# Two units of a scan stage spread from their parts, and the work of its last third put in another order

## The chip, the cores and the metric

The kernel runs on all eight cores of one Trainium2 chip. Each core works on two of the batch's sixteen sequences, alone: no core waits for another. A core has a TensorE (PE, matmuls), a VectorE (DVE), a ScalarE (ACT), a GpSimd (POOL) and a SyncE (SP), which issues DMAs; each runs its own list of instructions in the order of that list and waits on semaphores. The metric is the device time of the slowest core in microseconds, as the median of several timed runs.

## The reference

The input x has shape (16, 750, 64): sequences, positions, channels. Three layers of a selective state space model come first, with the mean of position pairs taken between them, so that their lengths are 750, 375 and 187. One layer is:

```python
A = -jnp.exp(A_log)                                       # 64 channels x 64 states
dbc = jnp.einsum('ble,ce->blc', x, W_dbc)
delta, Bm, Cm = jnp.split(dbc, [DT_RANK, DT_RANK + N_STATE], axis=-1)
delta = jax.nn.softplus(jnp.einsum('blr,er->ble', delta, W_dt) + b_dt)
dA = jnp.exp(delta[..., None] * A)                        # b, l, channel, state
dBx = (delta * x)[..., None] * Bm[:, :, None, :]
_, hs = jax.lax.associative_scan(combine, (dA, dBx), axis=1)   # h[l] = dA[l] h[l-1] + dBx[l]
y = jnp.einsum('blen,bln->ble', hs, Cm)
return y + Dp * x
```

Four attention and feed-forward layers follow on the 187 positions that are left. The change doesn't touch them.

## The kernel before

**Units and groups.** For one sequence and one layer there are 64 channels times 64 states of recurrences. A unit is what one instruction can hold: 128 partitions (two channels with their 64 states) by up to 750 columns. In the first layer a unit is one pair of channels (a segment of 750); in the second it holds two segments of 375, in the third four of 187. A group is one layer of one sequence. Six groups follow each other on a core: units 0 to 31 and 32 to 63 (first layer, sequence h = 0 and 1), 64 to 79 and 80 to 95 (second), 96 to 103 and 104 to 111 (third). They are called groups 0 to 5 here, `ALL[0]` to `ALL[5]` in the code. Groups 4 and 5 have 8 units each; what the text calls the last group is the work from unit 104 on.

**A unit's way.** TensorE spreads one row of delta (per channel) over the 64 partitions of its states, and likewise one row of delta times x: a matmul of a 0/1 selector with the stack, into PSUM (`spread_delta`, `spread_dx`, both through `spread`, L386). The stack holds three bf16 parts of each float32 row (upper, middle, low) on partitions 0 to 31, 32 to 63 and 64 to 95; one matmul over all 96 rows adds the parts up again. DMAs on SP's queue put the parts there from the tile `part` (`load_stack`, L315 and L319), six or twelve for a group. ScalarE makes the decay from the spread of delta, exp(A times it), in place in PSUM (L625). VectorE multiplies the other spread by B (`product`, L666) and scans (L683). GpSimd weighs the state with C (L284). TensorE sums the 64 states of a channel (`add_units`, L460) into the bank ysum, which was opened by `start_sums` (L445) with D times x.

**Units on GpSimd.** For every fourth unit from `POOL_FROM` to `POOL_UNTIL` GpSimd makes the product (L752), from a row of delta times x that DMAs spread over the partitions (`load_rows`, L339) out of a copy in DRAM (`store_rows`, L303). TensorE makes no second spread for these units.

**The next group's input.** While a group runs, the inputs of the next one are prepared, at steps j within the group that the table `steps` names. TensorE projects (`project_raw` L366, `project_bc` L375); ScalarE makes the softplus from it (L539 to L548) and copies B and C; VectorE forms delta (`form_delta`, L701) and delta times x (L705), then the remainder after the upper part (`leave`, L710) and the low part (`take_low`, L714); ScalarE takes the upper and the middle part (L558, L562). In groups 1 to 4 the four VectorE instructions stand in the list ahead of `scan(u)` of that step: at units 40, 72, 88 and 99. `TAKE_LAST` says at which step the last group's input, the sums of the group before it, is copied.

**What sets the order.** Each engine has one loop over the units, and every step in it calls its helpers in a fixed order. Tables of numbers set the rest: `GAPS` and `BUSY_SPREADS` say how many matmuls without use (`add_zeros` L468, and L382) stand at a unit, `POOL_LEAD` how far GpSimd's products go ahead, `added_until` which unit's sums TensorE must have added at a step. SP's list is sorted by due times. A ring of four state tiles and three product tiles ties the engines together.

## Time and profile before

| what | value |
|---|---|
| median of 3 timed runs | 449.54 us (449.26 to 449.6) |
| the profiled execution | 450.38 us |
| its span, on core 6, the slowest | 448.4 us (cores: 445.3 to 448.4) |
| TensorE busy | 392.6 us, 88% |
| VectorE busy | 345.9 us, 77% |
| GpSimd busy | 246.6 us, 55% |
| TensorE's weight loads | 206.1 us, 46% |
| ScalarE busy | 201.2 us, 45% |

The span is from the first to the last instruction of one core, and the metric is a little over a microsecond longer. A share of busy time is a mean over two stages with different limits: the scan stage takes the first 293 us, the layers of attention the rest. TensorE's share holds the matmuls without use. In a timeline each row gives the start in the span, the duration, the line and what was read and written; the brackets at its end give how long the engine had sat idle and who released it.

### The profile page before, as it was taken

Reading aid. Unit: us, or ns where it says so; the run is one execution under the profiler, and the core shown is the slowest. Engines: PE = TensorE matmul, PEld = TensorE weight load, DVE = VectorE, ACT = ScalarE, POOL = GpSimd, SP = SyncE. Lnnn points to the kernel's source line nnn. Section 1 sums busy time; section 2 is a strip of 40 time slices with the busy share of each in tenths; the row PEclk is TensorE's granted clock in tenths of the full one; section 3 lists DMA queues with packets and bytes.
Section 4 is the critical chain, followed back from the end, with each engine's and each line's share of the span. In section 5 each row is a group of like instructions: output and inputs, shape, how many; then the busy total and the mean of one; then the engine's idle time right before and its main releaser. Section 6 shows DMA issues by size and latency. Waiting matters only on the chain. (4 is left out here: it accounts for less than half of the span.)

```text
span 448.4 us, 7485 instructions; the slowest of 8 cores (445.3 to 448.4 us)
## 1 busy us (share of the span) xinstructions
PE 392.6 (88%) x2878; PEld 206.1 (46%) x2878; DVE 345.9 (77%) x460; ACT 201.2 (45%) x433; POOL 246.6 (55%) x174
## 2 busy tenths in 40 slices
PE   8978888889989898999989958979978878998896
PEld 3622233333433344555555635546545525665463
DVE  5899999998999999999999868944745504453643
ACT  5534434335433344644454734435635305454451
POOL 2779999998699999788978774710010100001000
PEclk9998999999999999999999988999999997999999
DMA  6499771100151120027004030000000092000000
GB/s 185 94 249 289 237 212 34 40 30 1 35 139 34 35 55 16 8 52 115 0 16 74 5 46 3 0 2 1 1 1 1 1 138 66 3 2 1 1 0 10
DMA packets 14833, 25.07 MB, mean 56 GB/s; under 512 B 3046, under 2 KB 10958, under 8 KB 14798
## 3 DMA queue, kind: packets, MB, share of 16 engines
q1 hardware_dynamic: 14798, 24.59, 22.9%
q8 instruction: 23, 0.38, 0.4%
q14 instruction: 12, 0.10, 0.1%
HBM read 20.65 MB, written 1.92 MB: 50 GB/s over the span
## 5 line engine op out<-in xcount | busy, mean ns | idle before, releaser
L284 POOL TENSOR_TENSOR ssm_weighed<-ssm_state,ssm_c_rep 128x750 f32<-128x750 f32 (+1 forms) x111 | 190.6, 1733 | 40.7 <-DVE ssm_state L683 40.2
L625 ACT ACTIVATE work<-work,a_neg 128x750 f32<-128x750 f32 (+2 forms) x192 | 108.1, 598 | 138.6 <-PE work L386 135.1
L683 DVE TENSOR_TENSOR_SCAN ssm_state<-work,ssm_dbx 128x750 f32<-128x750 f32 (+1 forms) x87 | 146.7, 1708 | 1.4 <-ACT work L625 1.2
L386 PE MATMUL work<-ssm_stack,ssm_weights 128*128 128x512 bf16 (+6 forms) x525 | 91.0, 286 | 23.8 <-DVE ssm_state L683 10.8
L460 PE MATMUL ysum<-ssm_weighed,ssm_weights 128*32 128x187 f32 (+1 forms) x640 | 93.0, 405 | 0.4 <-POOL ssm_weighed L284 0.3
L666 DVE TENSOR_TENSOR ssm_dbx<-work,ssm_b_rep 128x750 f32<-128x750 f32 (+1 forms) x87 | 79.7, 917 | 8.6 <-PE work L386 7.3
L386 PEld LDWEIGHTS work<-ssm_stack,ssm_weights 128*128 128x128 bf16 x525 | 39.9, 99 | 67.8 <-DVE ssm_state L683 27.7
L460 PEld LDWEIGHTS ysum<-ssm_weighed,ssm_weights 128*32 128x32 f32 x640 | 32.6, 110 | 39.0 <-issue 29.3
L752 POOL TENSOR_TENSOR ssm_pool_dbx<-ssm_rows_in,ssm_b_rep 128x750 f32<-128x750 f32 (+1 forms) x25 | 43.6, 1743 | 2.0 <-DMA ssm_rows_in<-dx_rows 2.0
L683 DVE TENSOR_TENSOR_SCAN ssm_state<-work,ssm_pool_dbx 128x750 f32<-128x750 f32 (+1 forms) x25 | 42.8, 1710 | 1.7 <-ACT work L625 1.6
L468 PE MATMUL ysum<-ssm_idle 128*64 128x256 bf16 (+1 forms) x318 | 42.4, 266 | 0.0
L468 PEld LDWEIGHTS ysum<-ssm_idle 128*64 128x64 bf16 x318 | 27.5, 110 | 24.3 <-issue 24.3
L1438 ACT ACTIVATE post_g<-banks,post_weights 128x374 f32<-128x374 f32 x50 | 27.7, 572 | 22.5 <-PE banks L1349 13.0
L1528 DVE TENSOR_TENSOR post_weighed<-post_g,banks 128x374 f32<-128x374 f32 x48 | 23.6, 541 | 16.7 <-PE banks L1371 11.7
L1330 POOL CAST post_b_parts<-post_weights 96x128 bf16<-96x128 f32 x4 | 1.1, 287 | 55.9 <-DVE hidden L1531 55.9
L1326 POOL MEMSET post_parts<- 96x192 f32 x3 | 0.8, 254 | 55.7 <-DVE hidden L1533 53.3
L1576 PE MATMUL banks<-post_weights 128*128 128x512 bf16 x92 | 25.3, 380 | 0.0
L382 PE MATMUL work<-ssm_idle 128*128 128x256 bf16 x96 | 18.7, 277 | 6.7 <-DVE ssm_state L683 4.3
L1220 DVE TENSOR_REDUCE post_top<-banks 128x2 f32<-128x374 f32 (+1 forms) x18 | 8.1, 479 | 18.4 <-PE banks L1068 15.8
L1184 ACT ACTIVATE post_prob<-banks,post_top 128x187 f32<-128x187 f32 x30 | 12.1, 425 | 19.3 <-DVE post_top L1220 19.3
L1362 PE MATMUL banks<-post_weighed,post_weights 128*64 128x187 f32 x192 | 19.7, 334 | 0.0
L1357 PE MATMUL banks<-apart,post_weights 128*128 128x374 f32 x56 | 19.6, 490 | 0.2
(177 smaller groups left out, 370.7 us busy)
## 6 DMA issues: line engine op xcount, KB each, us to landing
ssm_rows_in<-dx_rows SPq DMA_DIRECT2D x44, 187.5 KB, 4.4
post_weights<-post_w SPq DMA_DIRECT2D x5, 957.5 KB, 10.9
post_weights<-post_w SPq DMA_DIRECT2D x3, 957.0 KB, 9.6
skew<-padded SPq DMA_DIRECT2D x3, 376.0 KB, 8.8
ssm_stack<-ssm_part SPq DMA_DIRECT2D x12, 93.8 KB, 3.2
ssm_rows_in<-dx_rows SPq DMA_DIRECT2D x12, 93.5 KB, 3.6
shifted<-skew SPq DMA_DIRECT2D x6, 184.1 KB
ssm_weights<-ssm_w SPq DMA_DIRECT2D x1, 995.0 KB, 8.9
```

The costliest lines, as they stand in the source:

```text
L284: return eng.tensor_tensor(segments(weighed[u % PAST][:, 0:gr.width], gr), segments(state[u % RING][:, 0:gr.width], gr), repeated(c_rep, g ...
L386: mm = pe.matmul(work[:, at + s * gr.L + a + first:at + s * gr.L + b], selector[:, 128 * (k % 16):128 * (k % 16) + 128], stack[gr.i % 2][k ...
L460: mm = pe.matmul(strip(gr, k), weights[:, YSEL + 62 - 2 * (k % 16):YSEL + 94 - 2 * (k % 16)], cols[half], start=False, stop=done)
L468: pe.matmul(y_sum[gr.own, gr.i % 2, 0:min(SPARE, gr.kept)], idle[:, 0:64], idle[:, 0:min(SPARE, gr.kept)], start=False, stop=False)
L625: op = act.activation(later, later, ACT.Exp, scale=a_neg[:, PAIRS * gr.layer + k:PAIRS * gr.layer + k + 1])
L666: dve.tensor_tensor(segments(dbx[n % 3][:, 0:gr.width], gr), segments(work[:, SPREAD:SPREAD + gr.width], gr), repeated(b_rep, gr), ALU.mul ...
L683: dve.tensor_tensor_scan(state[u % RING][:, 0:gr.width], work[:, at:at + gr.width], source[:, 0:gr.width], 0.0, ALU.mult, ALU.add).then_in ...
L752: pool.tensor_tensor(segments(pool_dbx[n % 3][:, 0:gr.width], gr), segments(rows_in[n % ROWS_IN][:, 0:gr.width], gr), repeated(b_rep, gr), ...
L1362: mm = pe.matmul(self.y[own(h)], w(L + "w2", self.order[u] * 64, 64), both(g, h), start=start, stop=stop)
L1438: act.activation(dst, src, self.func, bias=w(L + "b1", self.order[u], 1)).then_inc(self.activated.sem, 1)
L1528: dve.tensor_tensor(post.weighed[b % 4][:, :], post.g[self.shared + b][:, :], self.weight[(b // self.per) % 3], ALU.mult).then_inc(self.we ...
L1576: pe.matmul(self.banks[:, bank, :], self.ident_b[:, :], self.w("selector").bitcast(BF16)[:, 0:BANK_COLS], start=True, stop=True)
```

## The change

**The last group's first two units are spread from `part`.** `DIRECT_LAST = 2`: for units 104 and 105 TensorE doesn't read the stack but the three parts where they lie, with three matmuls of 32 rows each that add up in PSUM (`spread_parts`). The selector gets ones in rows 96 to 127 too. Units 106 on use the stack as before, and units 106 and 107 now ask for it.

**Units on GpSimd.** The first is unit 6 (before 10), which gets a lead of 3; the last is unit 102 (before 106). The last group therefore has none, and its store to DRAM and its loads of rows are gone.

**Order.** In VectorE's loop the four preparing instructions stand behind `scan(u)`. The sums of groups 1, 2 and 3 are opened at units 36, 67 and 83, ahead of the additions there, and no longer in `add_units` a unit later. For the last group, `TAKE_LAST` goes from step 1 to 2, raw and softplus from 2 to 3, the projection of B and C from 2 to 3 and their copy from 4 to 5; at unit 96 TensorE has to have added one unit less. The tables of fillers have other numbers: none at units 4, 37 and 38, others at 42, 74, 90 and 100. The first group's sums are opened at unit 3 (before 2).

```diff
-POOL_FROM = 10
+POOL_FROM = 6
...
+DIRECT_LAST = 2
...
+        self.direct = DIRECT_LAST if i == len(GROUPS) - 1 else 0
...
-GAPS.update({4: 4, 5: 6})
-GAPS.update({ALL[i].start + j: times for i, j, times in ((1, 9, 22), (2, 9, 26), (3, 9, 16), (4, 4, 14))})
-
-START_AT = 2
-POOL_UNTIL = ALL[5].start + 4
+GAPS.update({5: 6, ALL[1].start + 5: 0, ALL[1].start + 6: 0})
+GAPS.update({ALL[i].start + 10: times for i, times in ((1, 14), (2, 14), (3, 10))})
+
+BETWEEN = {ALL[4].start + 4: 12}
+
+START_AT = 3
+POOL_UNTIL = ALL[5].start
...
-TAKE_LAST = 1
+TAKE_LAST = 2
 
 
 def added_until(u):
 
-    return max(u - LAG(u), HURRY - 1 if u >= HURRY else 0)
+    return max(u - LAG(u), HURRY - 2 if u == HURRY else HURRY - 1 if u > HURRY else 0)
+
+
+SUMS_AT = {ALL[1].start + 4: ALL[1], ALL[2].start + 3: ALL[2], ALL[3].start + 3: ALL[3]}
...
-POOL_LEAD = {u: 3 if u >= ALL[5].start else RING + 1 for u in POOL_UNITS}
+POOL_LEAD = {u: RING + 1 if u > POOL_FROM else 3 for u in POOL_UNITS}
...
-        return {"take": TAKE_LAST, "project": TAKE_LAST, "raw": 2, "soft": 2, "form": 3, "left": 3, "low": 3, "high": 4, "middle": 4,
-                "project_bc": [(2, 0), (2, 1)], "take_bc": [(4, 0), (4, 1)]}
+        return {"take": TAKE_LAST, "project": TAKE_LAST, "raw": 3, "soft": 3, "form": 3, "left": 3, "low": 3, "high": 4, "middle": 4,
+                "project_bc": [(3, 0), (3, 1)], "take_bc": [(5, 0), (5, 1)]}
...
-                    due += [(stored, 0, store_rows, (gr,)), (ready + 1, 0, load_stack, (gr,))]
+                    due += [(stored, 0, store_rows, (gr,))] if any(PLACE[u][0] is gr for u in POOL_UNITS) else []
+                    due += [(ready + 1, 0, load_stack, (gr,))]
...
+                def spread_parts(u, t, at):
+
+                    gr, j = PLACE[u]
+                    for s in range(3):
+                        wait_part(pe, gr, s)
+                    for n, k in enumerate(gr.pairs(j)):
+                        base = (gr.own, gr.other)[t].start + 32 * (k // 16)
+                        for a, b in bank_pieces(at + n * gr.L, gr.L):
+                            first = 1 if t == 0 and gr.segs > 1 and a == 0 else 0
+                            for s in range(3):
+                                mm = pe.matmul(work[:, at + n * gr.L + a + first:at + n * gr.L + b],
+                                               selector[base:base + 32, 128 * (k % 16):128 * (k % 16) + 128],
+                                               mirrored(gr, 1 + s)[base:base + 32, a + first:b], start=s == 0, stop=s == 2)
+                    return mm
...
+                    if j < gr.direct:
+                        return
+                    if j < 2 or DIRECT <= u < DIRECT + 2 or gr.direct and j < gr.direct + 2:
...
-                    spread(u, 0, DECAY[u % 2]).then_inc(delta_ready, 1)
+                    spread_it = spread_parts if PLACE[u][1] < PLACE[u][0].direct else spread
+                    spread_it(u, 0, DECAY[u % 2]).then_inc(delta_ready, 1)
...
-                    if us[0] == gr.start and gr.i:
+                    if us[0] == gr.start and gr.i > 3:
...
+                    add_zeros(BETWEEN.get(u, 0))
                     following = u + 2 if not on_pool(u + 2) else u + 3
                     if not on_pool(u + 1) and following < total:
                         spread_dx(following)
                     if u == START_AT:
                         start_sums(first)
+                    if u in SUMS_AT:
+                        start_sums(SUMS_AT[u])
...
+                    if u >= DIRECT:
+                        scan(u)
                     after = groups[gr.i + 1] if 0 < gr.i < last - 1 else None
                     for step, prepare in (("form", form_delta), ("left", leave), ("low", take_low)) if after is not None else ():
                         if j == steps(after)[step]:
                             prepare(after)
-                    if u >= DIRECT:
-                        scan(u)
...
-    for r in range(96):
+    for r in range(128):
```

VectorE in group 1, around the preparation of group 2's input. Rows of L683 are scans (the order lists them under another operation's name), rows of L666 products; the tiles' last digit is the buffer. Before:

```order
L683 SCALAR_TENSOR_TENSOR ssm_state3<-work,ssm_dbx1 128x750
L666 TENSOR_TENSOR ssm_dbx0<-work,ssm_b_rep1 128x750
L701 TENSOR_TENSOR ssm_formed<-ssm_formed,ssm_soft 64x375
L705 TENSOR_TENSOR ssm_formed<-ssm_formed,x1 64x375
L710 TENSOR_TENSOR ssm_left<-ssm_formed 128x375
L714 TENSOR_TENSOR ssm_part<-ssm_left 128x375
L683 SCALAR_TENSOR_TENSOR ssm_state0<-work,ssm_dbx2 128x750
L683 SCALAR_TENSOR_TENSOR ssm_state1<-work,ssm_dbx0 128x750
```

After, where the scan is L715, the product L698 and the four preparing instructions are L733 to L746:

```order
L698 TENSOR_TENSOR ssm_dbx2<-work,ssm_b_rep1 128x750
L715 SCALAR_TENSOR_TENSOR ssm_state0<-work,ssm_dbx1 128x750
L733 TENSOR_TENSOR ssm_formed<-ssm_formed,ssm_soft 64x375
L737 TENSOR_TENSOR ssm_formed<-ssm_formed,x1 64x375
L742 TENSOR_TENSOR ssm_left<-ssm_formed 128x375
L746 TENSOR_TENSOR ssm_part<-ssm_left 128x375
L715 SCALAR_TENSOR_TENSOR ssm_state1<-work,ssm_dbx2 128x750
L698 TENSOR_TENSOR ssm_dbx0<-work,ssm_b_rep1 128x750
```

The scan into state0, unit 40's, has moved ahead of the four; behind them stands the scan of unit 41.

TensorE from unit 36 to unit 38, where L386 (L396 after) is a spread, L382 (L392) and L468 (L497) are fillers, L460 (L489) an addition, L445 (L474) the opening of the sums and L366 (L376) a projection. Before:

```order
L386 MATMUL work<-ssm_stack11,ssm_weights 128x238
L382 MATMUL work<-ssm_idle 128x256 x2
L386 MATMUL work<-ssm_stack10,ssm_weights 128x512
L386 MATMUL work<-ssm_stack10,ssm_weights 128x238
L445 MATMUL ysum<-x0,ssm_weights 64x375 x2
L460 MATMUL ysum<-ssm_weighed4,ssm_weights 32x375
L460 MATMUL ysum<-ssm_weighed5,ssm_weights 32x375
L460 MATMUL ysum<-ssm_weighed4,ssm_weights 32x375
L460 MATMUL ysum<-ssm_weighed5,ssm_weights 32x375
L366 MATMUL ysum<-x1,ssm_weights 64x375
L468 MATMUL ysum<-ssm_idle 64x256 x4
L386 MATMUL work<-ssm_stack11,ssm_weights 128x512
```

After:

```order
L396 MATMUL work<-ssm_stack11,ssm_weights 128x512
L396 MATMUL work<-ssm_stack11,ssm_weights 128x238
L474 MATMUL ysum<-x0,ssm_weights 64x375 x2
L392 MATMUL work<-ssm_idle 128x256 x2
L396 MATMUL work<-ssm_stack10,ssm_weights 128x512
L396 MATMUL work<-ssm_stack10,ssm_weights 128x238
L489 MATMUL ysum<-ssm_weighed4,ssm_weights 32x375
L489 MATMUL ysum<-ssm_weighed5,ssm_weights 32x375
L489 MATMUL ysum<-ssm_weighed4,ssm_weights 32x375
L489 MATMUL ysum<-ssm_weighed5,ssm_weights 32x375
L376 MATMUL ysum<-x1,ssm_weights 64x375
L396 MATMUL work<-ssm_stack11,ssm_weights 128x512
```

The two matmuls that open the sums now stand behind the second of the two spreads at unit 36, ahead of unit 38's spread with its fillers, and the four fillers behind the projection are gone.

TensorE at the entry into the last group, where the rows with ssm_stack1 belong to units 104 on. Before:

```order
L386 MATMUL work<-ssm_stack00,ssm_weights 128x186
L386 MATMUL work<-ssm_stack01,ssm_weights 128x186
L386 MATMUL work<-ssm_stack00,ssm_weights 128x137
L386 MATMUL work<-ssm_stack00,ssm_weights 128x49
L386 MATMUL work<-ssm_stack01,ssm_weights 128x186
L386 MATMUL work<-ssm_stack10,ssm_weights 128x187 x2
L386 MATMUL work<-ssm_stack10,ssm_weights 128x138
L386 MATMUL work<-ssm_stack10,ssm_weights 128x49
L386 MATMUL work<-ssm_stack10,ssm_weights 128x187
L460 MATMUL ysum<-ssm_weighed1,ssm_weights 32x187 x4
L468 MATMUL ysum<-ssm_idle 64x187 x4
L386 MATMUL work<-ssm_stack10,ssm_weights 128x186 x2
```

After, where L411 is the spread from the parts:

```order
L396 MATMUL work<-ssm_stack00,ssm_weights 128x186
L396 MATMUL work<-ssm_stack01,ssm_weights 128x186
L396 MATMUL work<-ssm_stack00,ssm_weights 128x137
L396 MATMUL work<-ssm_stack00,ssm_weights 128x49
L396 MATMUL work<-ssm_stack01,ssm_weights 128x186
L411 MATMUL work<-ssm_part,ssm_weights 128x187 x6
L411 MATMUL work<-ssm_part,ssm_weights 128x138 x3
L411 MATMUL work<-ssm_part,ssm_weights 128x49 x3
L411 MATMUL work<-ssm_part,ssm_weights 128x187 x3
L489 MATMUL ysum<-ssm_weighed1,ssm_weights 32x187 x4
L497 MATMUL ysum<-ssm_idle 64x187 x4
L411 MATMUL work<-ssm_part,ssm_weights 128x186 x6
```

The same place in the row is taken by spreads of fifteen matmuls in place of five, which read ssm_part; the addition behind the first of them and its fillers stand as before.

## Rows read from the trace of the kernel before

**Rows 1.** The page's part 2: VectorE's busy tenths in 40 slices of the span.

```profile
DVE  5899999998999999999999868944745504453643
```

**Rows 2.** VectorE's timeline, middle of group 1: start, duration (us), line, operation.

```profile
132.52 3.35 DVE L683 TENSOR_TENSOR_SCAN ssm_state<-work,ssm_dbx 128x750 f32<-128x750 f32 x2
135.78 0.92 DVE L666 TENSOR_TENSOR ssm_dbx<-work,ssm_b_rep 128x750 f32<-128x750 f32 x1
136.61 1.71 DVE L683 TENSOR_TENSOR_SCAN ssm_state<-work,ssm_pool_dbx 128x750 f32<-128x750 f32 x1
```

**Rows 3.** VectorE's timeline at the entry into the last group; brackets: idle, releaser.

```profile
246.35 3.33 DVE L683 TENSOR_TENSOR_SCAN ssm_state<-work,ssm_dbx 128x748 f32<-128x748 f32 x2
...
252.15 1.72 DVE L683 TENSOR_TENSOR_SCAN ssm_state<-work,ssm_pool_dbx 128x748 f32<-128x748 f32 x1 [1.64 <-ACT work L625]
...
269.41 0.94 DVE L666 TENSOR_TENSOR ssm_dbx<-work,ssm_b_rep 128x748 f32<-128x748 f32 x1 [4.04 <-PE work L386]
...
275.80 1.72 DVE L683 TENSOR_TENSOR_SCAN ssm_state<-work,ssm_dbx 128x748 f32<-128x748 f32 x1 [0.31 <-ACT work L625]
```

**Rows 4.** TensorE's timeline in the same stretch.

```profile
268.52 0.79 PE L386 MATMUL work<-ssm_stack,ssm_weights 128*128 128x187 bf16 x5 [4.71 <-DMA ssm_stack<-ssm_part]
...
278.83 0.83 PE L460 MATMUL ysum<-ssm_weighed,ssm_weights 128*32 128x187 f32 x8
...
283.14 0.83 PE L386 MATMUL work<-ssm_stack,ssm_weights 128*128 128x186 bf16 x10
```

**Rows 5.** SyncE's timeline: issuing of the last group's stack.

```profile
260.91 7.54 SPq L319 DMA_DIRECT2D ssm_stack<-ssm_part  x12
```

**Rows 6.** VectorE's timeline at the preparations of groups 2, 3 and 4.

```profile
111.27 1.50 DVE L701 TENSOR_TENSOR ssm_formed<-ssm_formed,ssm_soft 64x375 f32<-64x375 f32 x1
112.90 0.54 DVE L705 TENSOR_TENSOR ssm_formed<-ssm_formed,x 64x375 f32<-64x375 f32 x1
...
114.53 3.32 DVE L683 TENSOR_TENSOR_SCAN ssm_state<-work,ssm_dbx 128x750 f32<-128x750 f32 x2
...
187.62 0.69 DVE L701 TENSOR_TENSOR ssm_formed<-ssm_formed,ssm_soft 64x375 f32<-64x375 f32 x1 [0.68 <-ACT ssm_soft L548]
...
225.98 1.25 DVE L701 TENSOR_TENSOR ssm_formed<-ssm_formed,ssm_soft 64x187 f32<-64x187 f32 x1
227.37 0.35 DVE L705 TENSOR_TENSOR ssm_formed<-ssm_formed,x 64x187 f32<-64x187 f32 x1
...
228.41 1.71 DVE L683 TENSOR_TENSOR_SCAN ssm_state<-work,ssm_dbx 128x750 f32<-128x750 f32 x1
```

**Rows 7.** GpSimd's timeline beside the first and the third of them.

```profile
110.56 1.81 POOL L284 TENSOR_TENSOR ssm_weighed<-ssm_state,ssm_c_rep 128x750 f32<-128x750 f32 x1 [1.26 <-DVE ssm_state L683]
...
118.15 1.79 POOL L752 TENSOR_TENSOR ssm_pool_dbx<-ssm_rows_in,ssm_b_rep 128x750 f32<-128x750 f32 x1
...
223.71 3.32 POOL L284 TENSOR_TENSOR ssm_weighed<-ssm_state,ssm_c_rep 128x750 f32<-128x750 f32 x2
```

**Rows 8.** VectorE's timeline: the product of unit 40.

```profile
107.85 0.94 DVE L666 TENSOR_TENSOR ssm_dbx<-work,ssm_b_rep 128x750 f32<-128x750 f32 x1 [1.71 <-PE work L386]
```

**Rows 9.** TensorE's timeline ahead of that product.

```profile
102.13 0.39 PE L382 MATMUL work<-ssm_idle 128*128 128x256 bf16 x2 [0.96 <-DVE ssm_state L683]
...
102.77 1.53 PE L445 MATMUL ysum<-x,ssm_weights 64*64 64x375 f32 x4
...
106.44 0.62 PE L468 MATMUL ysum<-ssm_idle 128*64 128x256 bf16 x4
```

**Rows 10.** GpSimd's timeline: the weighing of unit 4.

```profile
28.47 1.79 POOL L284 TENSOR_TENSOR ssm_weighed<-ssm_state,ssm_c_rep 128x750 f32<-128x750 f32 x1 [2.21 <-DVE ssm_state L683]
```

**Rows 11.** Tile ssm_rows_in, 19.1 to 20.4 us: issues (count, ns, when), landing.

```profile
L339 SPq DMA_DIRECT2D ssm_rows_in<-dx_rows x2: 594/600/605, 19.2 to 19.8; - x2
...
DMA to landing us min/median/max: 3.5/4.3/5.2
```

**Rows 12.** VectorE's timeline: the scan of unit 9.

```profile
39.11 1.72 DVE L683 TENSOR_TENSOR_SCAN ssm_state<-work,ssm_dbx 128x750 f32<-128x750 f32 x1 [0.90 <-ACT work L625]
```

4 lines of the change are left out of this document (2 added, 2 removed).

## The prediction

> **What bounds the kernel now.** I read the page's busy tenths first. VectorE (DVE) stands at 8 or 9 from the second slice to the 26th, but for a 6 in the 24th, and drops behind it [rows 1]: the scan stage has one bound, DVE, and what follows is a chain that the change doesn't touch. Then DVE's timeline in the middle of the stage, for the step of a unit: two scans in a row start 1.63 us apart, and a product ahead of a scan adds 0.83 [rows 2]. Four units with three products make 9.0 us, and nothing but DVE's own order holds them up there. So each microsecond that DVE waits, or spends on something else, is one of the stage. Third, the places where DVE does not keep this step: the entry into the last group, where it waits 4.04 us for a spread [rows 3]; the preparations of a next group's input, one each in groups 1 to 4 [rows 6]; and single waits, of which the 1.71 us ahead of unit 40's product are the largest in group 1 [rows 8].
>
> For the entry I followed the wait to its end: TensorE (PE) waits 4.71 us for the stack's DMAs [rows 4], and SyncE issues twelve of them in 7.54 us from 260.91 on [rows 5]. For the preparations I laid GpSimd's (POOL's) timeline beside DVE's, because the first of the four instructions takes 1.50 us in one group and 0.69 in the next, with the same shape [rows 6].
>
> **Unit 6 on POOL.** DVE loses one product, 0.83 us [rows 2]. The cover: POOL idles 2.21 us ahead of unit 4's weighing [rows 10], and a product there costs about what a weighing does, 1.79 [rows 7]. Its rows take the place in SP's queue that unit 10's had; issued from 19.2 to 19.8, they land at most 5.2 us later [rows 11], by 25.0, and product 6 is done by 26.8. Scan 4 ends just ahead of the 28.47 of its weighing, and scan 6 is a scan and a product behind that. If the rows came later, POOL's weighings would slip first, and the ring of four states lets them. Value -0.83; ends 0 and -1.73, since the 0.90 that scan 9 waits for ScalarE [rows 12] may go with it. I keep that wait.
>
> **Sums opened sooner, in group 1.** Ahead of product 40, PE has in a row: unit 38's spread, the opening of the sums (1.53), an addition, a projection and four fillers (0.62, 0.56 between starts) [rows 9]. Just before, it idled 0.96 us for a scan. The opening moves into that idle time and past it, which saves 0.96, not 1.53; the fillers go. Together 1.52 of the 1.71 that DVE waits [rows 8]. In groups 2 and 3 DVE waits for nothing at that place. Value -1.52, ends -1.71 and -0.56 (the fillers alone).
>
> **Preparations behind the scan, groups 1 to 3.** Four instructions move as they are behind scan(u); in group 2 the wait of 0.68 us for the softplus [rows 6] goes. What is late next is POOL. Before, the first of the four, which has two SBUF inputs, ends 0.40 us after POOL's weighing in group 1 (110.56 + 1.81 = 112.37, against 112.77) and 0.20 us after it in group 3 (227.03, against 227.23) [rows 6, 7]. Twice the length, twice the rest: it runs when POOL has finished. The other three then find POOL idle, because POOL waits for the scan behind them. After the change that scan stands ahead of them, and POOL's weighing of the same unit becomes ready just as the first instruction starts. It gets in when this one ends, and the second, 0.13 us behind the first, waits a whole weighing.
>
> Price in group 1: the first alone 0.54 (as the second), a weighing 1.81, the second's 0.41, the rest 1.63 - 0.54 = 1.09: 3.85 us, against 114.53 - 111.27 = 3.26, so +0.59. Group 2, with a weighing of 1.66: 3.70 against 0.68 + 0.82 + 1.63 = 3.13, +0.57. Group 3: 0.35 + 1.66 + 0.20 + 0.69 = 2.90 against 2.43, +0.47 [rows 6, 7]. Sum +1.6. Ends: with no POOL instruction between, 2.30, 2.30 and 1.52, thus -2.7; with two in each, the weighing and the product that POOL has next (1.79, about 1.65 twice, rows 7), +6.7.
>
> The Trainium skill has this as a rule (SBUF — State Buffer, Who interferes with whom): a VectorE instruction with two SBUF inputs and a GpSimd one that reads SBUF exclude each other, and who starts first keeps the port for its whole instruction. The 0.40 and 0.20 us agree, and the rule speaks against this edit. The page also has a blocked side go on about 115 ns after the holder's end (section A bandwidth-pool intuition that's wrong), an estimate by which POOL would get into the gap of 0.13 us and into none of the others, which are 0.03 wide, so the sum would stay as it is; no row here shows it.
>
> **The last group.** From the start of scan 96 to that of scan 105 it is 29.45 us [rows 3]; behind that, DVE has the same instructions as before. After the change: nine scans of 1.63 (14.67), seven products of 0.83 (5.81; unit 106 comes back from POOL), the preparation at 2.90 as in group 3, and two waits. The first is scan 98's, 1.64 before [rows 3]: PE put four additions of 0.83 [rows 4] ahead of that unit's spread; now three, so 0.8 is left. The second is new. A spread from parts has 15 matmuls where the stack's had 5. At 0.83 for ten [rows 4] it takes 1.25 us; 0.79 for five, right behind that wait [rows 4], makes 2.4 the other end. The spread now waits for the three parts instead of the stack; these are ready at 246.35 + 6.5 (four scans) + 1.7 (two products) + 0.8 + 2.9 = 258.2, and PE asks at about 263, so the additions queued behind it are not held. But four such spreads follow closely: from product 103's end PE has spread, addition, fillers, spread, spread, 1.25 + 0.83 + 0.62 + 1.25 + 1.25 = 5.2, while DVE has scan, product, scan, 4.1. Product 105 waits 1.1. Sum 14.67 + 5.81 + 2.90 + 0.8 + 1.1 = 25.3, a gain of 4.2. Ends: at 2.4 us a spread PE needs 3.4 more, gain 0.8; without the weighing and the new wait, gain 6.7.
>
> The stack is still loaded, for units 106 on, and SP loses five DMAs ahead of it (the store and unit 106's rows). Its last DMA is issued 7.5 us behind the parts [rows 5], at 265.8, and unit 106 asks at 263.1 + 5.2 + 0.83 + 1.25 = 270.4; the landing has 4.6 us.
>
> **Sum.** -0.83 - 1.52 + 1.6 - 4.2 = -4.9 us. The profiled execution took 450.38 us, 448.4 of it span; it would take 445.5. The median of the three timed runs, 449.54, lies 0.84 below it, and I carry that over: **444.6 us**. Its own range is 442.6 (scan 9's 0.9 and the new wait of 1.1 gone) to 448.0 (the slow end of the spread from parts).
>
> **Rivals.** *No exclusion:* POOL takes longer to start than DVE needs from one of the four to the next, and none of its instructions gets between. For it, the gaps are 0.13 and 0.03 us; against it, the weighing is already waiting when the first instruction ends. The four preparations cost 5.7 less: 438.9. *Two of POOL's in groups 1 to 3,* where a product stands right behind the weighing (at 118.15 it follows without idle time, rows 7): 5.1 more, 449.7, no change. *Slower:* two in the fourth preparation as well, if POOL is a weighing behind by then: 6.7 more, 451.3. It decides from the point where a preparation costs over 2.0 us more than before, since the gains elsewhere are 0.83 + 1.52 + 4.7 = 7.0 and another 0.9 can't be told. Against it: in the last group POOL has no product left. *The entry stays late:* PE's 15 matmuls don't keep the stack's rate, 448.0, or the stack lands behind unit 106's question.
>
> **How the numbers follow.** Forecast 0.53; no exclusion 0.22; two in three preparations 0.10; two in all four 0.09; late entry 0.06. Within 0.2% (448.64 to 450.44, about what a measurement of this kernel can tell from no change) lie the third case and a little of the last: 0.11. Faster 0.53 + 0.22 + 0.05 = 0.80; slower 0.09. The range takes in the first two cases and the late entry, 438.5 to 448.6, and leaves out 0.19 above.
>
> **What will show it.** Right: no DMA wait at the last group's first spreads; about 1 us of wait ahead of product 105; product 40 with at most 0.3; scan 6 with none. In the preparations the second instruction, not the first, is the long one, near 1.9 us, and ends 0.4 or 0.2 after POOL's weighing. Wrong: all four short (no exclusion), or the third long too (a second POOL instruction); spreads from parts of over 1.6 us; a lower granted clock of PE in the idle time that longer preparations leave it.

## The result, and the profile after

The changed kernel takes **455.06 us** (median of 4 runs, 454.36 to 455.49), the kernel before 449.57 (449.26 to 449.75): a ratio of 1.0109, 95% interval 1.0094 to 1.0125. It is slower by 5.5 us where 4.9 us faster was forecast, and it lies 6.5 us above the range. The profiled execution took 454.76 us, 4.38 more than that of before. The metric is 2.06 us longer than the span of the slowest core here, and 1.98 before: two microseconds, not a little over one.

The page of the changed kernel, its span and of part 2 the busy tenths of VectorE and TensorE's granted clock in 40 slices:

```profile
span 452.7 us, 7502 instructions; the slowest of 8 cores (446.2 to 452.7 us)
...
DVE  6879999999989999988999999944645504453653
...
PEclk9969999999699999979999999999999997999999
```

And the clock row of the page before:

```profile
PEclk9998999999999999999999988999999997999999
```

VectorE is as full as in [rows 1], and its hole in the 24th slice, the entry into the last group, is gone. But the clock row has new holes: a 6 in the third slice, where before had an 8 in the fourth, a 6 in the 11th and a 7 in the 18th. The last two stand right behind the preparations of the inputs of groups 2 and 3.

The table is put together from the traces. For each of the eight cores it takes the time from the start of one scan to that of another, and gives the median over the cores. E1 to E10 are the experiments below.

| from scan to scan | before | after | E1 | E2 | E3 | E4 | E10 | what lies in it |
|---|---|---|---|---|---|---|---|---|
| 0 to 5 | 14.79 | 13.96 | 13.96 | 14.09 | 13.96 | 13.96 | 14.79 | product 6 |
| 5 to 9 | 9.89 | 9.59 | 10.15 | 10.71 | 10.64 | 10.77 | 9.00 | start, clock |
| 37 to 39 | 6.71 | 5.13 | 5.15 | 5.14 | 5.14 | 5.14 | 6.71 | sums of group 1 |
| 39 to 41 | 7.46 | 9.27 | 6.36 | 7.77 | 9.27 | 7.75 | 9.25 | preparation |
| 41 to 64 | 52.39 | 54.05 | 52.40 | 52.99 | 52.41 | 52.39 | 54.95 | |
| 64 to 71 | 15.85 | 16.54 | 16.55 | 16.54 | 16.54 | 16.55 | 15.85 | sums of group 2 |
| 71 to 73 | 7.30 | 9.08 | 6.50 | 7.73 | 9.08 | 7.30 | 9.08 | preparation |
| 73 to 87 | 31.83 | 34.86 | 32.06 | 32.06 | 32.06 | 32.04 | 31.85 | sums of group 3 |
| 87 to 89 | 6.50 | 8.20 | 5.57 | 6.85 | 8.20 | 6.50 | 8.19 | preparation |
| 89 to 97 | 17.95 | 18.68 | 17.96 | 18.27 | 17.96 | 17.95 | 17.99 | |
| 97 to 105 | 27.90 | 23.12 | 23.25 | 23.60 | 23.13 | 23.05 | 30.38 | preparation, entry |
| 111 to the end | 158.0 | 157.9 | 157.3 | 157.7 | 156.0 | 158.3 | 158.4 | attention layers |

From before to after the gains are there: 0.8, 1.6 and, at the last group, 4.8 us. Against them stand three preparations (1.81 + 1.78 + 1.70 = 5.3), what follows each of them (1.66, 3.03, 0.73) and 0.7 from scan 64 to 71. The 0.3 from scan 5 to 9 is no clear gain: the cores lie from 8.99 to 9.97 us before and from 8.98 to 10.66 after.

**The start.** VectorE's timeline, the scan of unit 6, on the core with the longest span (as all rows of the changed kernel below):

```profile
31.85 1.72 DVE L715 TENSOR_TENSOR_SCAN ssm_state<-work,ssm_pool_dbx 128x750 f32<-128x750 f32 x1 [1.57 <-ACT work L657]
```

TensorE's granted clock is at its lower level, 1.2 GHz, for 6.8 us from 24.6 on here, and ScalarE's decay, made from TensorE's spread, comes late. Six of the eight cores have such a wait at this scan, 0.41 to 1.57 us. Before, none had; there five cores waited some 0.9 us at scan 9 [rows 12], which after the change none does.

**The preparation.** VectorE's timeline in group 1 of the changed kernel; L715 is the scan, L733 to L746 are the four preparing instructions:

```profile
108.85 1.71 DVE L715 TENSOR_TENSOR_SCAN ssm_state<-work,ssm_dbx 128x750 f32<-128x750 f32 x1
110.47 0.52 DVE L733 TENSOR_TENSOR ssm_formed<-ssm_formed,ssm_soft 64x375 f32<-64x375 f32 x1
111.12 1.95 DVE L737 TENSOR_TENSOR ssm_formed<-ssm_formed,x 64x375 f32<-64x375 f32 x1
113.11 2.04 DVE L742 TENSOR_TENSOR ssm_left<-ssm_formed 128x375 f32<-128x375 f32 x1
115.18 0.55 DVE L746 TENSOR_TENSOR ssm_part<-ssm_left 128x375 bf16<-128x375 f32 x1
115.65 1.71 DVE L715 TENSOR_TENSOR_SCAN ssm_state<-work,ssm_dbx 128x750 f32<-128x750 f32 x1
```

GpSimd's timeline beside it (L293 weighs, L784 is its product):

```profile
110.70 1.97 POOL L293 TENSOR_TENSOR ssm_weighed<-ssm_state,ssm_c_rep 128x750 f32<-128x750 f32 x1 [0.35 <-DVE ssm_state L715]
112.63 2.11 POOL L784 TENSOR_TENSOR ssm_pool_dbx<-ssm_rows_in,ssm_b_rep 128x750 f32<-128x750 f32 x1
...
117.51 1.81 POOL L293 TENSOR_TENSOR ssm_weighed<-ssm_state,ssm_c_rep 128x750 f32<-128x750 f32 x1 [2.76 <-DVE ssm_state L715]
```

Read the ends. The weighing ends at 112.67, VectorE's second instruction 0.40 us later (111.12 + 1.95 = 113.07). GpSimd's product ends at 114.74, VectorE's third 0.41 later (115.15). Before the change the long one was the first, and alone [rows 6, 7]. Now two are long, each by one GpSimd instruction: 5.18 us from the first's start to the next scan, where 3.85 was predicted.

**Behind it.** TensorE's timeline there (L497 are fillers, L396 the spreads of the next units):

```profile
112.95 1.72 PE L497 MATMUL ysum<-ssm_idle 128*64 128x256 bf16 x14
117.42 1.64 PE L396 MATMUL work<-ssm_stack,ssm_weights 128*128 128x512 bf16 x4 [2.75 <-DVE ssm_state L715]
...
125.19 0.81 PE L396 MATMUL work<-ssm_stack,ssm_weights 128*128 128x512 bf16 x4
```

Windows of 6 us (busy time and count by engine, then the granted clock, DMA share and GB/s):

```profile
110.00:116.00 6.00, 4.66 (x30) 2.29 (x28) 5.80 (x6) 1.68 (x4) 4.40 (x3) 1.00 0.10 24
116.00:122.00 6.00, 4.56 (x12) 1.51 (x13) 6.00 (x5) 1.71 (x3) 3.58 (x2) 0.56 0.14 37
122.00:128.00 6.00, 6.00 (x34) 2.19 (x32) 4.13 (x4) 2.98 (x4) 4.08 (x3) 0.87 0.70 189
```

TensorE is through with its fillers at 114.67 and idles 2.75 us for the scan. Then the granted clock falls to 0.56 in the window, most of it spent at the level of 1.2 GHz, and four matmuls of a spread that take 0.81 us at 2.4 GHz take 1.64. A product and a scan that follow on VectorE wait for late spreads, the scan by way of ScalarE:

```profile
123.00 0.94 DVE L698 TENSOR_TENSOR ssm_dbx<-work,ssm_b_rep 128x750 f32<-128x750 f32 x1 [0.72 <-PE work L396]
...
126.71 1.72 DVE L715 TENSOR_TENSOR_SCAN ssm_state<-work,ssm_dbx 128x750 f32<-128x750 f32 x1 [1.15 <-ACT work L657]
```

**The last group.** VectorE's timeline from scan 96 (at 255.13) to scan 105 (at 279.87):

```profile
255.13 3.31 DVE L715 TENSOR_TENSOR_SCAN ssm_state<-work,ssm_dbx 128x748 f32<-128x748 f32 x2
...
260.24 1.72 DVE L715 TENSOR_TENSOR_SCAN ssm_state<-work,ssm_pool_dbx 128x748 f32<-128x748 f32 x1 [0.97 <-ACT work L657]
...
264.92 1.57 DVE L737 TENSOR_TENSOR ssm_formed<-ssm_formed,x 64x187 f32<-64x187 f32 x1
...
276.57 0.94 DVE L698 TENSOR_TENSOR ssm_dbx<-work,ssm_b_rep 128x748 f32<-128x748 f32 x1 [0.21 <-PE work L411]
...
279.87 1.71 DVE L715 TENSOR_TENSOR_SCAN ssm_state<-work,ssm_dbx 128x748 f32<-128x748 f32 x1
```

TensorE's spreads from the parts in it:

```profile
272.28 1.15 PE L411 MATMUL work<-ssm_part,ssm_weights 32*128 32x187 bf16 x15
...
274.57 1.89 PE L411 MATMUL work<-ssm_part,ssm_weights 32*128 32x186 bf16 x30
```

The 29.45 us of [rows 3] are 24.74, and the wait of 4.04 is 0.21. A fall of the clock went with it: before, the lower level stands here on all eight cores, for 6.8 us from 264 to 267 on; after, on none.

**Sums of group 2.** VectorE ahead of scan 69, a wait that was not there before:

```profile
181.74 1.72 DVE L715 TENSOR_TENSOR_SCAN ssm_state<-work,ssm_dbx 128x750 f32<-128x750 f32 x1 [0.77 <-ACT work L657]
```

TensorE ahead of it (L474 opens the sums, L489 adds):

```profile
177.60 0.87 PE L474 MATMUL ysum<-x,ssm_weights 64*64 64x187 f32 x4
178.40 1.52 PE L489 MATMUL ysum<-ssm_weighed,ssm_weights 128*32 128x375 f32 x8
```

At unit 67 the opening now stands beside the last addition of group 1's units, which is nearly twice as long as one of group 2's (1.52 against 0.85 us); the spread of unit 69 comes behind both.

### The profile page after: what moved, and what is told of

It is laid out like the page before. It is cut to its first block and busy times, and to the rows that moved or that the text cites. A ratio compares the mean times of both kernels' runs of the same rounds, so it can differ in the third digit from the quotient of the medians.

```text
span 452.7 us, 7502 instructions; the slowest of 8 cores (446.2 to 452.7 us)
## 1 busy us (share of the span) xinstructions
PE 395.2 (87%) x2885; PEld 205.5 (45%) x2885; DVE 352.6 (78%) x460; ACT 200.7 (44%) x433; POOL 248.5 (55%) x174
## 5 line engine op out<-in xcount | busy, mean ns | idle before, releaser
L293 POOL TENSOR_TENSOR ssm_weighed<-ssm_state,ssm_c_rep 128x750 f32<-128x750 f32 (+1 forms) x111 | 191.5, 1737 | 43.9 <-DVE ssm_state L715 42.7
L715 DVE TENSOR_TENSOR_SCAN ssm_state<-work,ssm_dbx 128x750 f32<-128x750 f32 (+1 forms) x87 | 147.1, 1707 | 3.1 <-ACT work L657 2.8
L396 PE MATMUL work<-ssm_stack,ssm_weights 128*128 128x512 bf16 (+9 forms) x508 | 91.3, 290 | 25.8 <-DVE ssm_state L715 17.2
L489 PE MATMUL ysum<-ssm_weighed,ssm_weights 128*32 128x187 f32 (+1 forms) x640 | 92.9, 404 | 0.4 <-POOL ssm_weighed L293 0.3
L698 DVE TENSOR_TENSOR ssm_dbx<-work,ssm_b_rep 128x750 f32<-128x750 f32 (+1 forms) x87 | 79.7, 916 | 4.8 <-PE work L396 3.2
L396 PEld LDWEIGHTS work<-ssm_stack,ssm_weights 128*128 128x128 bf16 x508 | 38.3, 99 | 71.0 <-DVE ssm_state L715 34.4
L489 PEld LDWEIGHTS ysum<-ssm_weighed,ssm_weights 128*32 128x32 f32 x640 | 32.4, 110 | 39.4 <-issue 29.6
L784 POOL TENSOR_TENSOR ssm_pool_dbx<-ssm_rows_in,ssm_b_rep 128x750 f32<-128x750 f32 (+1 forms) x25 | 44.6, 1782 | 1.8 <-DMA ssm_rows_in<-dx_rows 1.8
L715 DVE TENSOR_TENSOR_SCAN ssm_state<-work,ssm_pool_dbx 128x750 f32<-128x750 f32 (+1 forms) x25 | 42.7, 1710 | 2.6 <-ACT work L657 2.5
L497 PE MATMUL ysum<-ssm_idle 128*64 128x256 bf16 (+1 forms) x282 | 39.9, 273 | 0.0
L497 PEld LDWEIGHTS ysum<-ssm_idle 128*64 128x64 bf16 x282 | 24.9, 112 | 24.8 <-issue 24.4
L392 PE MATMUL work<-ssm_idle 128*128 128x256 bf16 x96 | 18.7, 277 | 6.1 <-DVE ssm_state L715 3.9
```

The costliest lines, as they stand in the source:

```text
L293: return eng.tensor_tensor(segments(weighed[u % PAST][:, 0:gr.width], gr), segments(state[u % RING][:, 0:gr.width], gr), repeated(c_rep, g ...
L396: mm = pe.matmul(work[:, at + s * gr.L + a + first:at + s * gr.L + b], selector[:, 128 * (k % 16):128 * (k % 16) + 128], stack[gr.i % 2][k ...
L489: mm = pe.matmul(strip(gr, k), weights[:, YSEL + 62 - 2 * (k % 16):YSEL + 94 - 2 * (k % 16)], cols[half], start=False, stop=done)
L497: pe.matmul(y_sum[gr.own, gr.i % 2, 0:min(SPARE, gr.kept)], idle[:, 0:64], idle[:, 0:min(SPARE, gr.kept)], start=False, stop=False)
L698: dve.tensor_tensor(segments(dbx[n % 3][:, 0:gr.width], gr), segments(work[:, SPREAD:SPREAD + gr.width], gr), repeated(b_rep, gr), ALU.mul ...
L715: dve.tensor_tensor_scan(state[u % RING][:, 0:gr.width], work[:, at:at + gr.width], source[:, 0:gr.width], 0.0, ALU.mult, ALU.add).then_in ...
```

## The experiments

The theory (A): the preparations and GpSimd's instructions exclude each other, each GpSimd instruction that is ready gets in, and the long preparation lets TensorE idle until its clock falls. Rivals: the four are long for a reason of their own (B), the clock falls for another reason (C, D), the loss is in another edit (E). E1 to E4 ran on one chip (before: 450.45 us there), E5 to E8 on one (before 451.76), E9 and E10 on one (before 450.51). Ratios are to these, as recorded with their 95% intervals; they need not be the quotient of the two medians.

**E1: GpSimd waits until a preparation is done.**

```diff
+                    gr, j = PLACE[u]
+                    if 0 < gr.i < last - 1 and j == steps(groups[gr.i + 1])["low"]:
+                        pool.wait_ge(low_ready, 2 + groups[gr.i + 1].formed)
                     if u not in DVE_WEIGHED:
                         weigh(pool, u).then_inc(weighed_ready, 1)
```

> The changed kernel, but GpSimd waits with the weighing of units 40, 72, 88 and 99 until the four preparing instructions behind that unit's scan are done, so that nothing of GpSimd runs beside them. Theory A (GpSimd's weighing and product get in between the four and hold them up, and the long preparation then lets TensorE idle and its clock fall): the four take 2.3, 2.3, 1.5 and 1.5 us from the first's start to the next instruction, against 5.2, 4.9, 4.1 and 2.75 in the changed kernel, 9.3 us less in all; TensorE's idle times of 2.98, 3.25 and 2.67 us behind its fillers shrink to under 0.7, the granted clock stays at 1.00 there, another 5 us: 440.5 us (439 to 442.5). Theory B (the four are long for a reason of their own, such as waits on each other, and GpSimd only happens to run beside them): they stay as long, and GpSimd is later by as much: 455 us or more. Theory C (exclusion yes, but the clock falls for another reason): 446 us.

Measured: 443.85 us, ratio 0.9834 (0.9792 to 0.9876); the 440.5 expected would be 0.980 of the kernel before, inside the interval. VectorE's four instructions in group 1:

```profile
111.18 0.51 DVE L733 TENSOR_TENSOR ssm_formed<-ssm_formed,ssm_soft 64x375 f32<-64x375 f32 x1
111.83 0.55 DVE L737 TENSOR_TENSOR ssm_formed<-ssm_formed,x 64x375 f32<-64x375 f32 x1
112.41 0.55 DVE L742 TENSOR_TENSOR ssm_left<-ssm_formed 128x375 f32<-128x375 f32 x1
112.99 0.55 DVE L746 TENSOR_TENSOR ssm_part<-ssm_left 128x375 bf16<-128x375 f32 x1
```

GpSimd's weighing, now behind them:

```profile
113.62 1.82 POOL L293 TENSOR_TENSOR ssm_weighed<-ssm_state,ssm_c_rep 128x750 f32<-128x750 f32 x1 [2.57 <-DVE ssm_part L746]
```

2.28 us in place of 5.18, with the same four instructions in the same order. Theory B is out. The stretches behind (41 to 64, 73 to 87, 89 to 97) are at 52.40, 32.06 and 17.96, those of a clock that holds, on all cores; so C is out too. Of the fourth preparation little came: GpSimd, later by then, weighed unit 98 beside its first instruction.

**E2: one GpSimd instruction in place of two.**

```diff
-POOL_LEAD = {u: RING + 1 if u > POOL_FROM else 3 for u in POOL_UNITS}
+POOL_LEAD = {u: 3 if u <= POOL_FROM else RING if u in (46, 78, 94) else RING + 1 for u in POOL_UNITS}
```

> The changed kernel, but GpSimd's product for units 46, 78 and 94 stands one unit later in its list, behind the weighing of unit 41, 73 and 89, so that only one GpSimd instruction is ready while the four preparing instructions run. Theory A: the second of the four stays long (about 1.9, 1.8 and 1.6 us), the third falls from 2.04, 1.91 and 1.71 to 0.55, 0.55 and 0.35, so a preparation is 1.45 us shorter, 4.3 us in the three; TensorE's idle time goes from about 3 to 1.5 us, and whether its clock then still falls decides between 445.5 us (it holds) and 450.7 (it falls as before). Theory B: no change, 455 us.

Measured: 449.50 us, ratio 0.9975 (0.9952 to 0.9998). VectorE's second and third instruction:

```profile
111.80 1.96 DVE L737 TENSOR_TENSOR ssm_formed<-ssm_formed,x 64x375 f32<-64x375 f32 x1
113.79 0.55 DVE L742 TENSOR_TENSOR ssm_left<-ssm_formed 128x375 f32<-128x375 f32 x1
```

The only weighing beside them:

```profile
111.38 1.97 POOL L293 TENSOR_TENSOR ssm_weighed<-ssm_state,ssm_c_rep 128x750 f32<-128x750 f32 x1 [0.34 <-DVE ssm_state L715]
```

From scan 39 to 41 it is 7.77 us: with none, one and two GpSimd instructions in the preparation 6.36, 7.77 and 9.27. This is what the prediction's sum had priced, one each. TensorE idled 1.3 us behind its fillers in the first preparation, 1.9 in the second and, on all cores but one, 1.3 in the third, and the clock fell behind them on four, two and five of the eight cores, so the time lies between the two that were named.

**E3: fillers for the longer wait.**

```diff
-GAPS.update({ALL[i].start + 10: times for i, times in ((1, 14), (2, 14), (3, 10))})
+GAPS.update({ALL[i].start + 10: times for i, times in ((1, 38), (2, 48), (3, 38))})
```

> The changed kernel with more matmuls without use on TensorE behind the three preparations (38, 48 and 38 in place of 14, 14 and 10), which fill its idle times of 2.98, 3.25 and 2.67 us but for some 0.4 us and end before the scan that TensorE waits for. Theory A (the clock falls because TensorE idles there; the late spreads behind a preparation are the price): the preparations stay as long as in the changed kernel, the granted clock stays at 1.00 behind them, the stretches from scan 41 to 64, 73 to 87 and 89 to 97 go back to 52.4, 31.9 and 17.95 us (the median core has 54.05, 34.86 and 18.68 in the changed kernel): 5.3 us less, 449.7 us (449 to 451). Theory D (the clock falls for another reason, or the late spreads come from the new order on TensorE): 455 us or more, for the added matmuls.

Measured: 452.58 us, ratio 1.0025 (0.9995 to 1.0055). TensorE's fillers behind the preparation of group 1:

```profile
116.20 4.34 PE L497 MATMUL ysum<-ssm_idle 128*64 128x256 bf16 x38
```

The window in which the clock had fallen to 0.56:

```profile
116.00:122.00 6.00, 5.52 (x45) 4.37 (x43) 5.93 (x6) 2.98 (x5) 3.24 (x2) 1.00 0.16 42
```

The preparations are as long as in the changed kernel (9.27, 9.08, 8.20), and the stretches behind them are back on every core: 52.41, 32.06, 17.96. TensorE's longest idle time there is 0.5 us, and the clock falls on none of the eight cores. So the idle time is what the clock falls for there, and the fall costs 1.65 + 2.80 + 0.72 = 5.2 us on the median core. The 0.2 us that are left from 73 to 87 belong to the sums. The time itself fell less than expected: the ratio is 0.0084 under the changed kernel's, 3.8 us where 5.3 were expected. In the profiled execution the stretch from scan 5 to 9 took 10.64 us against 9.59, with the clock at its lower level near 25 to 30 us on seven cores, and on two cores the clock also fell near 10 us and scan 0 came some 3 and 4 us late.

**E4: the preparations ahead of the scan again,** with the fillers that the kernel before had for them.

```diff
-                    if u >= DIRECT:
-                        scan(u)
                     after = groups[gr.i + 1] if 0 < gr.i < last - 1 else None
                     for step, prepare in (("form", form_delta), ("left", leave), ("low", take_low)) if after is not None else ():
                         if j == steps(after)[step]:
                             prepare(after)
+                    if u >= DIRECT:
+                        scan(u)
...
-GAPS.update({ALL[i].start + 10: times for i, times in ((1, 14), (2, 14), (3, 10))})
-BETWEEN = {ALL[4].start + 4: 12}
+GAPS.update({ALL[i].start + j: times for i, j, times in ((1, 9, 22), (2, 9, 26), (3, 9, 16), (4, 4, 14))})
+BETWEEN = {}
```

> The changed kernel with the preparations put back ahead of their iteration's scan, and with the fillers of the kernel before for them (22, 26 and 16 at the unit behind, 14 at unit 100). All else stays changed. Theory A: what is left are the gains of the other edits as the changed kernel's trace shows them on its median core: entry into the last group -5.3, sums -1.6, unit 6 and the start -1.4, and a loss of 0.9 where the sums of groups 2 and 3 are opened: 449.6 - 7.4 = 442.2 us (441 to 443.5). Theory E (the loss is in another edit, such as the sums or the spread from parts, and the preparations only show it): 450 us or more.

Measured: 446.35 us, ratio 0.9896 (0.9847 to 0.9945): faster than before, so most of the loss is in the preparations and not in another edit. It gained less than expected, 4.7 of 7.4 us. 1.2 of it are in the stretch from scan 5 to 9, 10.77 against 9.59, where the clock fell on all cores near 26 us; the rest isn't in the table's stretches and stays open.

**E5: a combined version.** GpSimd waits at units 40, 72 and 88; only group 1's sums are opened sooner; the start as before.

```diff
+                    gr, j = PLACE[u]
+                    if 0 < gr.i < last - 2 and j == steps(groups[gr.i + 1])["low"]:
+                        pool.wait_ge(low_ready, 2 + groups[gr.i + 1].formed)
...
-SUMS_AT = {ALL[1].start + 4: ALL[1], ALL[2].start + 3: ALL[2], ALL[3].start + 3: ALL[3]}
+SUMS_AT = {ALL[1].start + 4: ALL[1]}
-                    if us[0] == gr.start and gr.i > 3:
+                    if us[0] == gr.start and gr.i > 1:
...
-GAPS.update({5: 6, ALL[1].start + 5: 0, ALL[1].start + 6: 0})
+GAPS.update({4: 4, 5: 6, ALL[1].start + 5: 0, ALL[1].start + 6: 0})
-START_AT = 3
+START_AT = 2
```

> The changed kernel with three edits: GpSimd waits at units 40, 72 and 88 as in the first experiment (not at 99, where it gained 0.6 us and cost 0.7), only the sums of group 1 are opened sooner (those of groups 2 and 3 as before), and at the start the first group's sums stand at unit 2 and four fillers at unit 4, as before. Theory A (each of these is a cost of its own): the stretch from scan 64 to 71 goes from 16.54 back to 15.85 us, from 73 to 87 from 32.06 to 31.83, from scan 5 to 9 from 10.2 to between 9.0 and 9.9, as the granted clock falls on fewer cores; preparations stay at 6.36, 6.5 and 5.6: 1.7 us less than the first experiment, that is 9 us less than the kernel before (ratio 0.980). Theory B (the wait at unit 69 comes from what stands late after the preparation or from the clock, not from the sums): 16.54 stays, ratio 0.983.

Measured: 443.27 us, ratio 0.9797 (0.9754 to 0.9840). From 64 to 71 it is 15.85 again, from 73 to 87 31.85: the openings in groups 2 and 3 had cost 0.7 and 0.2 us. From 5 to 9 it is 8.98 on the median core. In the traces of the changed kernel and of E1 to E4 the clock fell between 24 and 30 us on 35 of 40 cores; in those of E5 to E9, which open the first group's sums at unit 2 and have the four fillers again, on none of 40. So the two edits at the start together had let it fall; which of them did is not shown.

**E6: E5, but the last group spread from the stack.**

```diff
-DIRECT_LAST = 2
+DIRECT_LAST = 0
```

> The combined version of this batch, but the last group's first two units are spread from the stack as before (DIRECT_LAST = 0). GpSimd's units still end with unit 102, so the last group's store and rows stay gone from SP's queue. Theory F (the entry's gain of 5.3 us is the spread from the parts): TensorE waits 4 to 5 us for the stack again, the stretch from scan 101 to 105 goes from 10.2 to 14 or 15 us: 4 to 5 us more than the combined version. Theory G (some of it is the five DMAs that SP no longer has ahead of the stack): in the changed kernel the tenth DMA of the stack landed at 272.99 and TensorE started unit 104's spread at 270.19, so it waits 2.8 us, not 4.7: 3 us more than the combined version.

Measured: 446.45 us, 3.2 more than E5. TensorE at unit 104:

```profile
262.58 0.79 PE L396 MATMUL work<-ssm_stack,ssm_weights 128*128 128x187 bf16 x5 [3.17 <-DMA ssm_stack<-ssm_part]
```

From scan 97 to 105 it is 27.70 us against 24.87, and the clock falls there on all eight cores again, in E5 on none. So the spread from the parts is worth about 3 of the 4.8 us, with the clock that it keeps, as theory G had it; the wait for the stack is 3.17, not the 4.71 of [rows 4], without the store and the rows in SP's queue.

**E7: E5, but unit 6 on VectorE.**

```diff
-POOL_FROM = 6
+POOL_FROM = 10
...
-POOL_LEAD = {u: RING + 1 if u > POOL_FROM else 3 for u in POOL_UNITS}
+POOL_LEAD = {u: RING + 1 if u > 6 else 3 for u in POOL_UNITS}
```

> The combined version, but unit 6 is VectorE's again (POOL_FROM = 10). The prediction's term: a product of 0.83 us returns, and the wait ahead of scan 9 (0.90 in the kernel before, on cores whose clock fell there) may or may not: 0.8 us more than the combined version, 1.7 with the wait. Rival: the unit only moves the clock's fall on the first 40 us from one place to another, and nothing is gained: within 0.3 us of the combined version.

Measured: 444.47 us, 1.2 more than E5, which the ratios (0.9836 and 0.9797) don't tell apart. From scan 0 to 5 it is 14.79 against 13.96, and from 5 to 9 8.99 against 8.98: the term is 0.83 as predicted, without the wait of scan 9.

**E8: E5 with eight fillers more at unit 7.**

```diff
-GAPS.update({4: 4, 5: 6, ALL[1].start + 5: 0, ALL[1].start + 6: 0})
+GAPS.update({4: 4, 5: 6, 7: 8, ALL[1].start + 5: 0, ALL[1].start + 6: 0})
```

> The combined version with eight fillers more on TensorE at unit 7, where it sits idle for 1.13 us. If the fall of the granted clock in the first 40 us comes from TensorE's idle times there, it falls on fewer cores, and the stretch from scan 5 to 9 is 8.98 us on all: 0.7 us less than the combined version. If it comes from what stands before (units 2 to 5), no change, or 0.3 us more for fillers that run at half the clock and hold up unit 8's spread.

Measured: 443.30 us, nothing gained over E5. The stretch from 5 to 9 is 8.98 on all eight cores, as the first theory said, and the granted clock falls on none of them ahead of the attention layers; but these took 159.8 us on the median core, against 157.5. So what was won ahead did not shorten the whole; why is not shown.

**E9: E8, and GpSimd waits at unit 99 too.**

```diff
-                    if 0 < gr.i < last - 2 and j == steps(groups[gr.i + 1])["low"]:
+                    if 0 < gr.i < last - 1 and j == steps(groups[gr.i + 1])["low"]:
```

> The combined version with the eight fillers at unit 7, and GpSimd waits at unit 99 as well, as in the first experiment. In the combined version the first of the four instructions at unit 99 took 2.62 us on core 0, since GpSimd was late and had two weighings running one behind the other. Theory A: the stretch from scan 97 to 103 goes from 4.20 + 10.43 + 5.00 = 19.6 us to the 18.0 of the first experiment (3.87 + 8.84 + 5.32): 1.6 us less than the combined version, ratio 0.976. Rival: GpSimd, later by then, holds up scan 103 by as much: ratio 0.980.

Measured: **441.14 us**, ratio 0.9792 (0.9769 to 0.9815), the lowest time of all, though its ratio is not told apart from E5's. In E5 VectorE's first instruction at unit 99 was the long one,

```profile
250.75 2.60 DVE L733 TENSOR_TENSOR ssm_formed<-ssm_formed,ssm_soft 64x187 f32<-64x187 f32 x1
```

beside GpSimd's three weighings in a row:

```profile
248.31 4.83 POOL L293 TENSOR_TENSOR ssm_weighed<-ssm_state,ssm_c_rep 128x748 f32<-128x748 f32 x3
```

With the wait, the stretch from scan 97 to 103 is 17.90 us in place of 19.65 in E5 and 19.53 in E8, as theory A had it (18.0). The ratio is 0.003 above the expected one: the attention layers are at 160.0 us.

**E10: the kernel before with one edit,** the four instructions behind the scan, the fillers as they were.

```diff
+                    if u >= DIRECT:
+                        scan(u)
                     after = groups[gr.i + 1] if 0 < gr.i < last - 1 else None
                     for step, prepare in (("form", form_delta), ("left", leave), ("low", take_low)) if after is not None else ():
                         if j == steps(after)[step]:
                             prepare(after)
-                    if u >= DIRECT:
-                        scan(u)
```

> The kernel before with one edit alone: the four preparing instructions behind the scan of their iteration. The fillers stay as they were, at the unit behind (22, 26 and 16), so TensorE has none in its idle time during the preparation. Theory A: two GpSimd instructions in each of the first three preparations, 1.8, 1.8 and 1.7 us, some 0.5 in the fourth, and the granted clock falls behind each on every core, another 5.4 us or more: 11 us above the kernel before (ratio 1.024, 1.020 to 1.030). If the exclusion costs this much but the clock holds: ratio 1.013. If the loss needed the other edits too: ratio under 1.005.

Measured: 460.83 us, ratio 1.0237 (1.0217 to 1.0258), where theory A had 1.024. The preparations are at 9.25, 9.08 and 8.19, as in the changed kernel, 5.3 us in all. The rest of the total agrees by luck. Behind the first preparation 2.56 us were lost, but behind the second and third nothing (31.85 and 17.99), where a fall on every core was expected; and from scan 97 to 105 it is 2.5 us in place of some 0.5, since VectorE's wait for the stack's spread grew from 4.04 us to 5.67 (core 4).

The fillers of before do run beside the preparations here, against the expectation, but don't fill them. TensorE's next spread, behind the first preparation and behind the second (core 4):

```profile
119.38 0.49 PE L386 MATMUL work<-ssm_stack,ssm_weights 128*128 128x512 bf16 x2 [1.86 <-DVE ssm_state L683]
...
199.42 0.50 PE L386 MATMUL work<-ssm_stack,ssm_weights 128*128 128x374 bf16 x3 [2.26 <-DVE ssm_state L683]
```

All cores idle like this, and the clock falls on seven of the eight behind the first and on one behind the second; behind the third it falls on seven, for 3.4 us, without a loss. So the length of this one idle time does not settle whether the clock falls; what else does stays open. This edit alone costs nearly twice what the whole change does.

## Why the prediction was wrong, step by step

- **Unit 6 on POOL.** The product was right: -0.83 was said, the stretch from scan 0 to 5 gave -0.83, and E7 gave it back. Its sign, "scan 6 with none", did not come: six cores wait there, up to 1.57 us, behind a fall of the clock. The prediction put the later opening of the first group's sums and the missing fillers at unit 4 at nothing, without a reason; E5 shows that they let the clock fall. On the median core it is hidden, since the 0.90 of scan 9, which the prediction kept, went.
- **Sums opened sooner, in group 1.** Right: -1.52 was said, 1.58 came, product 40's wait is 0.13. **In groups 2 and 3** the step failed: the prediction costed them at nothing, since VectorE waits for nothing at that place. It looked at the wait and not at what TensorE has in that step afterwards: the opening and a long addition, ahead of a spread. 0.9 us (E5).
- **Preparations behind the scan.** The mechanism was right: POOL's weighing gets in when the first instruction ends, and the second is the long one (1.95 us, said to be near 1.9). The step that failed is the price of what follows, 1.63 - 0.54 = 1.09 us in group 1, which lets the third and fourth find POOL idle. The reason that held for this before, that POOL waits for the scan behind the four, was gone with the change. Two of POOL's in groups 1 to 3 was a rival, at a chance of 0.10, and the trace of before had a product right behind a weighing [rows 7]. POOL's product waited while VectorE's second ran, and got in ahead of the third, though that starts only 0.04 us behind the second's end. Priced +1.6, measured 5.3: 3.7 us. E2 has the case that was priced, at 0.31 + 0.43 + 0.35 = 1.1. The Trainium skill (SBUF — State Buffer, A bandwidth-pool intuition that's wrong) has a blocked side go on about 115 ns after the holder's end; the prediction took from it, as an estimate, that POOL gets into none of the gaps of 0.03 us, and the measurement decides against that.
- **PE's clock.** The step that was missing from the sum. The prediction named a lower clock in the idle time of longer preparations only as a sign of being wrong, and gave it no price and no chance. The reason to price it was in the diff: the fillers behind the preparations go from 22, 26 and 16 to 14, 14 and 10, a size for preparations of about 2.3 us, such as E1 has (there TensorE idles 0.3 us behind the 14 in group 1), and not for the 3.85 that the prediction itself expected. 5.2 us (E3). With the numbers of before, E10 still loses 2.6 behind the first.
- **The last group.** -4.2 was said, and from scan 96 to 105 it is 4.7. The preparation took 2.74 us (2.90 said), scan 98 waited 0.97 (0.8). Mis-sized was the new wait, 0.21 us where 1.1 stood: two spreads one behind the other take 1.89, not 2.50. The clock that no longer falls at this place is part of the gain, and had no term of its own.
- **The sum.** -0.8 - 1.6 + 0.9 + 5.3 + 5.2 - 4.8 gives 4.2 us; scan 0 comes 0.3 sooner and the stretch from 5 to 9 is 0.3 shorter, which makes it 3.6, near the 3.4 by which the sum over all stretches of the median core rose. The slowest core's span rose by 4.3. The range was wrong since each of its cases held the clock where it was.

## What to carry to other kernels

Instructions of VectorE with two SBUF inputs paid here for each GpSimd instruction that was ready beside them: put them where GpSimd waits, or let GpSimd wait for them, which cost little here. A step that takes longer also lengthens the idle time of the engines that wait for it, and where fillers hold TensorE's clock, they have to be sized for the step as it will be; price a fall of the clock like any other wait. And where work is moved into a step of an engine, add up all that this step then holds ahead of what the next engine waits for.

## What the runs showed of the hardware

A GpSimd instruction that VectorE holds up grows as well: the weighing takes 1.97 us and the product 2.11 beside the preparation, where a weighing alone takes 1.81 and a product 1.79 [rows 7]. VectorE's scans and products, which read one of their two inputs from PSUM, are not held up by them: in group 1 of the changed kernel a product from 117.28 on and the scan behind it take 0.91 and 1.71 us, as elsewhere, with GpSimd weighing beside them from 117.51 to 119.32.

The attention layers gave back part of what was won: 160.0 us in E9 against 158.0 before. TensorE waits there for a transfer through DRAM, on core 1:

```profile
361.12 6.43 PE L1103 MATMUL banks<-shifted,post_weights 128*128 128x374 f32 x10 [4.77 <-DMA shifted<-skew]
```

and on core 4, whose longest such wait this is, and whose DMAs into `skew` were issued 1.26 us sooner, each counted from its own core's start:

```profile
359.08 1.53 PE L1103 MATMUL banks<-shifted,post_weights 128*128 128x374 f32 x4 [0.51 <-DMA shifted<-skew]
```

The DMAs of that tile landed after 4.8 us (median) on core 4 and 7.9 on core 1, and from scan 111 to the end core 4 needed 153.4 us, core 1 160.5, with the granted clock at 1.00 from 358 to 364 us on the one and at 0.70 on the other. That cores which ask at the same time share the way to DRAM would explain it, but the traces don't show which ask at the same time, and no run here tested it.
